# Gates of the last two parts taken from the first tokens' heads; another bank, another tail order, clearing moved

### What does this kernel compute?

```python
# x, ctx: (128, 64, 128); 16 heads of 8; 8 experts of rank 64; g_xattn, g_ffn are scalars
x = x + tanh(g_xattn[0]) * attention(layernorm(x), ctx, ctx)      # softmax over all 64 keys, biases, then Wo
h = layernorm(x)
gates = softmax of the two largest of h[:, 0, :] @ Wr.T           # by the first token of each batch
mid = einsum('blh,erh->belr', h, A)
out = einsum('belr,ehr->belh', mid, Bw)
x = x + tanh(g_ffn[0]) * (h + einsum('be,belh->blh', gates, out))
```

### What was edited?

The first tokens' heads of the last two parts are normalised ahead of the rest (first_heads), put through Wo together with the residual input for 8 tokens alone (first_inputs, first_outputs), and the second half's logits and rstd come from these (first_tokens, first_variances, rstd_of_first_tokens). Heads of the last part go to ps_x, not ps_o, so times_v(3) no longer waits for the residual of part 2; attention_out(2), x1_T(2) and spread_gates(0) follow it. oT has two buffers. In the loop query_scores stands ahead of x1_T. The tail has another order on PE, DVE and ACT, without its keep_warm calls, and mix 2 is taken by ACT. One keep_warm of 256 columns stands ahead of set_up. POOL's clearing of vb[0] goes to ACT, and centre_rows to DVE, ahead of the first statistics.

```diff
...
-        oT = sb("oT", [P, PART_TOK])
+        oT = each(sb, "oT", 2, [P, PART_TOK])
...
         def x1T_bank(p):
-            return ps_x if p >= LAST - 1 else ps_y
-
-        route = (ps_x, ps_z)
-
+            return (ps_y, ps_y, ps_o, ps_x)[p]
+
+
+        def o_bank(p):
+            return ps_x if p == LAST else ps_o
...
+        first_cols = s_bank(3)[:, 0:CB]
+        first_rows = s_bank(3)[0:CB, 16:16 + D]
+        logits_of = (ps_x[0:CB, 0:EXPERTS], ps_z[0:CB, PART_TOK:PART_TOK + EXPERTS])
+        gates_area = (s_bank(0)[:, 16:16 + CB], s_bank(3)[:, 256:256 + CB])
+
+
         mix_banks = (s_bank(0), s_bank(1), s_bank(2), ps_y[:])
-        y2_areas = tuple(bank[:, 0:PART_TOK] for bank in (s_bank(3), s_bank(1), ps_o, s_bank(0)))
...
-            def centre_rows():
-
-
-                pool.memset(centre_hc[:], -1.0 / D).then_inc(hc_ready, 1)
-                pool.wait_ge(hc_ready, 1)
-                own = ident[0:16, 0:16].rearrange("p (o h) -> p o h", o=1)
-                pool.tensor_scalar(centre_hc[:].rearrange("p c (k h) -> p (c k) h", h=16)[:, 0:HC * HC:HC + 1, :], own.to_broadcast([16, HC, 16]),
-                                   ones_col[0:16, 0:1], -1.0 / D, ALU.mult, ALU.add).then_inc(hc_ready, 1)
-                pool.tensor_copy(h_rows[:], own.to_broadcast([16, EXPERTS, 16])).then_inc(hc_ready, 1)
+            def rstd_of_first_tokens():
+                pool.wait_ge(var_first_ready, 1)
+                pool.tensor_scalar(var_eps_first[:], var_first[:], ones_col[0:CB, 0:1], EPS, ALU.mult, ALU.add).then_inc(var_eps_first_ready, 1)
+                pool.wait_ge(var_eps_first_ready, 1)
+                pool.tensor_tensor(rstd_first[:], var_eps_first[:], minus_half[0:CB, 0:1], ALU.pow).then_inc(rstd_first_ready, 1)
...
             rstd1_of(0)
-
-            pool.wait_ge(k_masked, GROUP_HEADS)
-            centre_rows()
-            clear_vb(0)
             rstd1_of(1)
...
-            clear_vb(1)
+            pool.memset(vb[1][:], 0.0).then_inc(vb_cleared[1], 1)
...
-            for p in range(1, PARTS):
-                rstd2_of(p)
-                pick_first_tokens(p)
-            for p in MOE[0]:
-                add_residual(p)
+            rstd2_of(1)
+            pick_first_tokens(1)
+            rstd_of_first_tokens()
+            add_residual(0)
+            rstd2_of(2)
+            add_residual(1)
+            rstd2_of(3)
...
+            def take_first_tokens():
+                act.wait_ge(x_first_filled, 1)
+                copy(x_first[:], first_cols, x_first_taken)
+
+            def first_variances():
+                act.wait_ge(rows_filled, 1)
+                nc.scalar.activation(squares[:], first_rows, ACT.Square, scale=D ** -0.5, accum_out=var_first[:]).then_inc(var_first_ready, 1)
...
+            copy(vb[0][:].rearrange("p m a c -> p (m a c)").rearrange("p (n c) -> p n c", n=2), warm[:, None, :].to_broadcast([P, 2, TOK]), vb_cleared[0])
...
-                else:
-                    take_expert_products(1)
-                take_x1T(p - 1)
+                    take_x1T(p - 1)
+            take_expert_products(1)
+            take_first_tokens()
+            first_variances()
             take_mix(0)
+            tangent(1)
+            take_x1T(LAST - 1)
             take_mix(1)
-            take_x1T(LAST)
-            tangent(1)
             for p in MOE[0]:
                 scale_result(p)
+            take_mix(2)
+            take_x1T(LAST)
             take_mix(3)
...
+
+            def centre_rows():
+
+
+                nc.vector.memset(centre_hc[:], -1.0 / D).then_inc(hc_ready, 1)
+                dve.wait_ge(hc_ready, 1)
+                own = ident[0:16, 0:16].rearrange("p (o h) -> p o h", o=1)
+                nc.vector.tensor_scalar(centre_hc[:].rearrange("p c (k h) -> p (c k) h", h=16)[:, 0:HC * HC:HC + 1, :], own.to_broadcast([16, HC, 16]),
+                                        -1.0 / D, None, ALU.add).then_inc(hc_ready, 1)
+                nc.vector.tensor_copy(h_rows[:], own.to_broadcast([16, EXPERTS, 16])).then_inc(hc_ready, 1)
...
-            def last_heads():
+            def first_heads():
 
                 dve.wait_ge(den_filled, PARTS)
-                for t in range(PART_TILES):
-                    tile = slice(P * t, P * t + P)
-                    nc.vector.reciprocal(rden[:, tile], den_area(LAST)[:, tile]).then_inc(rden_ready, 1)
-                    dve.wait_ge(rden_ready, PARTS + t)
-                    dve.wait_ge(o_filled, PARTS)
-                    nc.vector.tensor_tensor(oT[:, tile], ps_o[:, tile], rden[:, tile], ALU.mult).then_inc(o_normed, 1)
-
-            def last_residual():
+                nc.vector.reciprocal(rden_first[:], den_area(LAST)[:, 0:PART_TOK:SEQ]).then_inc(rden_first_ready, 1)
+                dve.wait_ge(rden_first_ready, 1)
+                dve.wait_ge(o_filled, PARTS)
+                nc.vector.tensor_tensor(o_first[:], o_bank(LAST)[:, 0:PART_TOK:SEQ], rden_first[:], ALU.mult).then_inc(o_first_ready, 1)
+
+            def last_sums(t):
+                dve.wait_ge(den_filled, PARTS)
+                tile = slice(P * t, P * t + P)
+                nc.vector.reciprocal(rden[:, tile], den_area(LAST)[:, tile]).then_inc(rden_ready, 1)
+
+            def last_heads(t):
+
+                dve.wait_ge(rden_ready, PARTS + t)
+                dve.wait_ge(o_filled, PARTS)
+                tile = slice(P * t, P * t + P)
+                nc.vector.tensor_tensor(oT[LAST % 2][:, tile], o_bank(LAST)[:, tile], rden[:, tile], ALU.mult).then_inc(o_normed, 1)
+
+            def last_residual(t):
                 dve.wait_ge(xc_ready, PARTS)
-                for t in range(PART_TILES):
-                    dve.wait_ge(y_filled, PARTS + t)
-                    nc.vector.tensor_tensor(x1[LAST][:, t, :], last_y(t), xc[LAST][:, t, :], ALU.add).then_inc(x1_ready, 1)
-                    dve.wait_ge(x1_ready, PARTS + t)
-                    last = nc.vector.bn_stats(stats2[LAST][:, t, :], x1[LAST][:, t, :])
-                last.then_inc(ln2_steps, 1)
-                finish_statistics(ln2_steps, LAST, stats2[LAST], mean_var2[LAST], var_eps2[LAST])
+                dve.wait_ge(y_filled, PARTS + t)
+                nc.vector.tensor_tensor(x1[LAST][:, t, :], last_y(t), xc[LAST][:, t, :], ALU.add).then_inc(x1_ready, 1)
+                dve.wait_ge(x1_ready, PARTS + t)
+                last = nc.vector.bn_stats(stats2[LAST][:, t, :], x1[LAST][:, t, :])
+                if t == PART_TILES - 1:
+                    last.then_inc(ln2_steps, 1)
+                    finish_statistics(ln2_steps, LAST, stats2[LAST], mean_var2[LAST], var_eps2[LAST])
...
-                dve.wait_ge(rst_filled, n + 1)
-                nc.vector.tensor_scalar(gw[n][:, 0:1], top[n][:, 1:2], top[n][:, 0:1], ps_x[0:CB, EXPERTS:EXPERTS + 1],
-                                        ALU.subtract, ALU.mult).then_inc(drop_ready, 1)
+                if n == 0:
+                    dve.wait_ge(rst_filled, 1)
+                    rstd = ps_x[0:CB, EXPERTS:EXPERTS + 1]
+                else:
+                    dve.wait_ge(rstd_first_ready, 1)
+                    rstd = rstd_first[:, 0:1]
+                nc.vector.tensor_scalar(gw[n][:, 0:1], top[n][:, 1:2], top[n][:, 0:1], rstd, ALU.subtract, ALU.mult).then_inc(drop_ready, 1)
...
-                nc.vector.scalar_tensor_tensor(gmix[n][:], route[n][:, 16:16 + CB].rearrange("p (b o) -> p b o", o=1).to_broadcast([P, CB, 16]),
+                nc.vector.scalar_tensor_tensor(gmix[n][:], gates_area[n].rearrange("p (b o) -> p b o", o=1).to_broadcast([P, CB, 16]),
                                                0.5, h16_mask[:, None, :].to_broadcast([P, CB, 16]), ALU.mult, ALU.mult).then_inc(gmix_ready, 1)
-
-            def take_mix(m):
-                dve.wait_ge(wmix_filled[m], 1)
-                dst, src = copy_of_mix(m)
-                nc.vector.tensor_copy(dst, src).then_inc(wmix_taken[m], 1)
...
             nc.vector.memset(warm[:], 0.0).then_inc(warm_ready, 1)
             masks()
+            centre_rows()
...
-            for p in range(1, PARTS):
+            for p in range(1, LAST):
                 row_max(p)
-                if p == LAST:
-                    top_two(0)
-                    drop(0)
                 normalise_heads(p - 1)
-                if p < LAST:
-                    mask_keys(p + 1, (0, 1))
-                    take_queries(p + 1)
-                else:
-                    gate_rows(0)
+                mask_keys(p + 1, (0, 1))
+                take_queries(p + 1)
                 residual(p - 1)
-                if p == LAST:
-                    own_gates(0)
                 statistics2(p - 1)
-            last_heads()
-            last_residual()
+            row_max(LAST)
+            top_two(0)
+            drop(0)
+            normalise_heads(LAST - 1)
+            gate_rows(0)
+            first_heads()
+            last_sums(0)
+            last_heads(0)
+            own_gates(0)
```

(178 more changed lines are left out.)

### Where does the old version spend its time?

The page is one execution under the profiler, slowest core; times in us unless marked ns, Lnnn a source line. Parts: engine busy times, 40 slices in busy tenths (PEclk is TensorE's granted clock), DMA queues, the critical chain, the costliest instruction groups (busy, mean ns, idle before and its releaser), DMA issues.

```text
span 59.9 us, 2613 instructions; the slowest of 8 cores (57.4 to 59.9 us)
## 1 busy us (share of the span) xinstructions
PE 52.1 (87%) x1105; PEld 34.7 (58%) x1105; DVE 43.2 (72%) x125; ACT 33.2 (55%) x75; POOL 22.4 (37%) x49
## 2 busy tenths in 40 slices
PE   2999989969999999969999999997979986879800
PEld 0326436748378676545776676874648965259500
DVE  1734949999299699995999976999674986434440
ACT  2723419953686937999647999249940332250300
POOL 4896089850003999933920005000014005072000
PEclk9999999996569999999999999999999999999995
DMA  0788895000000000000000000000000000004122
GB/s 0 166 232 183 197 275 177 1 0 11 0 0 11 5 0 11 0 0 0 16 0 11 0 0 0 11 0 11 0 0 0 11 0 0 0 0 159 33 87 88
DMA packets 2318, 2.54 MB, mean 42 GB/s; under 512 B 257, under 2 KB 2050, under 8 KB 2306
## 3 DMA queue, kind: packets, MB, share of 16 engines
q1 hardware_dynamic: 2162, 2.23, 13.3%
q10 hardware_dynamic: 144, 0.13, 1.1%
HBM read 1.84 MB, written 0.52 MB: 40 GB/s over the span
## 4 chain that ended last, share of the span: by engine, by line
PE 66%; DVE 17%; ACT 4%; POOL 4%; issue 4%; DVEq 0%; POOLq 0%
PE ps_s L823 6%; PE ps_s L799 5%; PE ps_x L728 5%; PE ps_o L860 4%; PE ps_z L751 4%; DVE s_top L580 4%; PE ps_y L902 3%; PE ps_o L854 3%; PE ps_s L932 3%; PE ps_s L955 3%; DVE rden L604 3%; PE ps_x L774 3%; POOL xn L290 3%; PE ps_y L763 2%; PE ps_o L869 2%
## 5 line engine op out<-in xcount | busy, mean ns | idle before, releaser
L580 DVE TENSOR_REDUCE s_top<-ps_s 128x16 f32<-128x1024 f32 x8 | 9.4, 1220 | 1.9 <-PE ps_s L799 1.9
L300 POOL TENSOR_TENSOR rstd<-var_eps,minus_half 128x2 f32<-128x2 f32 x4 | 2.8, 701 | 19.8 <-DVE var_eps L538 19.8
L411 ACT ACTIVATE qm<-qT,head_mask 128x256 f32<-128x256 f32 x16 | 6.8, 497 | 1.3 <-DVE qT L571 1.3
L436 ACT ACTIVATE wT<-ps_s 128x2048 f32<-128x2048 f32 x3 | 5.6, 1870 | 1.1 <-PE ps_s L834 1.1
L823 PE MATMUL ps_s<-qm,kT 32*64 32x128 f32 x256 | 5.9, 296 | 0.0
L860 PEld LDWEIGHTS ps_o<-wT,vb 128*32 128x32 f32 x256 | 4.8, 110 | 1.4
L285 POOL TENSOR_TENSOR rstd<-var_eps,minus_half 128x2 f32<-128x2 f32 x4 | 2.8, 712 | 6.5 <-DVE var_eps L538 6.4
L604 DVE RECIPROCAL rden<-ps_o 128x256 f32<-128x256 f32 x3 | 5.2, 1746 | 0.0
L860 PE MATMUL ps_o<-wT,vb 128*32 128x64 f32 x256 | 5.0, 219 | 0.0
L290 POOL TENSOR_SCALAR xn<-xt,mean_var,rstd 128x128 f32<-128x128 f32 x6 | 4.7, 796 | 0.4 <-POOL rstd L285 0.2
L799 PE MATMUL ps_s<-km,qT 32*64 32x256 f32 x128 | 4.5, 387 | 0.1
(11 more groups left out here) (143 smaller groups left out, 109.9 us busy)
## 6 DMA issues: line engine op xcount, KB each, us to landing
xt<-x_dram SPq DMA_DIRECT2D x4, 128.0 KB, 4.8
cT<-ctxT_dram SPq DMA_DIRECT2D x4, 128.0 KB, 4.7
out_dram<-res SPq DMA_DIRECT2D x4, 128.0 KB, 2.0
a_in<-a_dram SPq DMA_DIRECT2D x1, 256.0 KB, 4.4
bwT<-bwT_dram SPq DMA_DIRECT2D x1, 256.0 KB, 5.4
w_rest<-w_rest_dram SPq DMA_DIRECT2D x1, 132.5 KB, 4.0
w_qk<-w_qk_dram ACTq DMA_DIRECT2D x1, 129.0 KB, 3.4
rows<-rows_dram SPq DMA_DIRECT2D x1, 0.5 KB
```

The source lines that it names most:

```text
L411: nc.scalar.activation(qm[:, :, j2, a, :], qT[p % 2][:].rearrange("p (b q) -> p b q", b=PART_B), ACT.Copy, scale=head_mask[:, j:j + 1]).th ...
L436: nc.scalar.activation(wT[p % 2][:].rearrange("p g a q -> p (g a q)"), ps_s[:], ACT.Exp, scale=DH ** -0.5).then_inc(weights_ready, GROUP_P ...
L580: nc.vector.tensor_reduce(s_top[p % 2][:, t, :, 0:GROUP_HEADS], scores[:, :, t, :, :], AX_X, ALU.max).then_inc(s_max, 1)
```

### How long did it take before?

| | before |
|---|---|
| time, median of 3 | 61.66 us (61.1 to 63.4) |
| profiled execution's time | 61.64 us |
| its span, slowest core (core 6) | 59.9 us |
| spans of the eight cores | 57.8, 57.6, 57.5, 57.9, 59.8, 57.5, 59.9, 57.4 us |
| granted TensorE clock, cores 4 and 6 | 0.971, 0.960; the others 0.988 to 1.000 |
| busy: PE, PEld, DVE, ACT, POOL | 52.1, 34.7, 43.2, 33.2, 22.4 us |
| chain that ended last | PE 66%, DVE 17%, ACT 4%, POOL 4%, issue 4% |

### Did it help?

New time over old: 0.988, so faster.

| | before | after |
|---|---|---|
| time, median of 20 | 61.79 us (60.88 to 64.16) | 60.75 us (60.09 to 65.33) |
| ratio | 1 | 0.988 [0.984, 0.992] |
| profiled execution: its time, span of its slowest core | 61.64, 59.9 us | 60.80, 58.7 us |
| fastest core of the profiled execution | 57.4 us (core 7) | 56.8 us (core 1) |
| busy: PE, PEld, DVE, ACT, POOL | 52.1, 34.7, 43.2, 33.2, 22.4 us | 51.7, 36.6, 43.2, 35.0, 20.3 us |

A forecast was written before the change was run, and what follows sets the result against it. PE, with one chain it waits for, was taken to bound the kernel's end; 61.66 less 1.5 (tail) and 0.4 (loop) gave 59.8, put at 59.5 us for the clock. Range 57.6 to 61.2; faster by over 2% 0.68.

The forecast's parts named there:

- 1.9 us forecast as saved work: Whole kernel: 1.5 us off the tail and 0.4 us off the loop, taking 61.66 us to 59.8.
- times_v can start at about 42.4: Last part's times_v: with another bank it starts at about 42.4 us, not 44.20, and ends near 44.4, not 46.1.
- The first tokens' small products add some 0.9 us of PE: Tail, ahead of the first mix: the first tokens' small products cost some 0.9 us of PE, against times_v's earlier start.
- 0.8 was forecast: Start of mix_experts(0): about 46.9 us against 46.09, as DVE runs four steps in a row; 0.8 us lost.
- That gap closes: Tail, from near 51.2 us: PE's 2.2 us of only warming matmuls vanish, as second gates are ready by about 50.5.
- The 1.5: Whole tail: the last result would end near 56.0 us instead of 57.5, with x1_T(2) added; 1.5 us saved.
- x1_T leaves the place ahead of query_scores ... about 0.4 us: Loop: x1_T (0.41 us) no longer stands where PE waited for the residual; about 0.4 us saved.
- POOL's clearing ... gives about nothing net: Start: POOL's clearing moves to engines that are idle early; about nothing net gained.
- The earlier xn(1) and one more warming matmul may save: Clock fall at 14 to 16 us on cores 4 and 6, costing 2.3 us of span: may sometimes be avoided.
- The 0.3 us taken off for the clock: Whole kernel: the sum of 59.8 us was put at 59.5, since the clock fall at 14 to 16 us may sometimes be saved.
- The strongest way to a slower end: Start and tail: clearing on ACT and DVE delays first statistics and keys, in-order waits open gaps; about 62.9 us.

### Why was the prediction wrong?

**The main cause.** The change gains 1.2% because the tail of a core that keeps its clock got 1.22 us shorter, while the start and the loop gave 0.57 us back: its last result starts at 54.07 us instead of 54.72. The slowest core, which is the metric, has a fall of the clock (to half speed for a few us) on top of that before and after; in the traced executions its place moved from 14 us to 47 us. The forecast was 59.5 us; 60.75 was measured. Of the 1.9 us forecast as saved work, 0.65 came: 0.28 was missing in the tail, and 0.97 in start and loop, where 0.4 was to be saved and 0.57 was lost.

- **"times_v can start at about 42.4", since the last heads get another bank: held.** On cores that keep their clock it starts 1.30 us earlier, and counted from the products ahead of it the whole wait of 1.87 us is gone.
- **"The first tokens' small products add some 0.9 us of PE": too small by half.** On a core that keeps its clock they take 1.87 us: 0.98 for the eight passes that add the residual input, 0.32 and 0.22 for the output products, 0.35 for the rest. Each of the eight passes loads 128 x 128 weights for two columns, and the loads fill 0.97 of 1.05 us. Taking the eight passes away alone moved the last result by 1.00 us, so they lie wholly on the path. Mixing begins 1.9 us later, where 0.8 was forecast; 0.57 of that is inherited from the start and the loop.
- **"That gap closes", as the second gates hang on the first tokens alone: held.** Behind the first mix the path to the last result shrank from 10.73 to 8.18 us. That is more than the gap of 2.2 us: an attention output (0.36 us) moved ahead of the mix, and two waits of PE went too, for the last residual (0.28 us) and for the copy of its transpose (0.47). In all the tail was forecast at 1.5 us and measured at 1.22. The 1.5 was not the sum of its own terms: the gap of 2.2, less the 0.8 lost ahead of the first mix and the 0.44 of x1_T(2), makes 1.0. So that the total came near is in part luck: the small products were priced too low, and the waits behind the mix were left out.
- **"x1_T leaves the place ahead of query_scores ... about 0.4 us": the step that failed worst, with the wrong sign.** The saving was read at one wait, the residual's. A second one ends almost at once: the scores' banks are free only when ACT's exp ends, at 24.96 and 33.11 us with the new order. x1_T (0.37 to 0.41 us) had been filling that wait; behind the scores it is added. With the old order put back alone, times_v of part 2 starts 0.41 us earlier and the last result 0.38 earlier.
- **"POOL's clearing ... gives about nothing net": it costs 0.28 us at the first key scores.** DVE was idle only until x came (3.5 us), and centre_rows ran from 3.09 to 4.88 there, so the first normalised input came 1.0 us later. Part of it came back, as POOL was free for the second part's statistics. With centre_rows given back to POOL, at a place where POOL is idle, the last result came 0.53 us earlier and the time was 60.04 us. The new place had a second price: with centre_rows on DVE, PE was slowed at 7 to 11 us on 12 of the 40 cores traced, up to half speed, which put most of them 1.0 to 1.2 us over the fastest; with it on POOL this was seen on none of 24.
- **"The earlier xn(1) and one more warming matmul may save" the fall at 14 us: half right, and another fall took its place.** The falls at 14 us are gone from the traces, with the warming matmul and without it. With them went most of the executions in which a core's mean clock was 0.943 or less: 5 of 15 before, 1 of 20 after, and times above 63 us in 9 of 20 and 1 of 20. With the start and the loop as before and the tail alone changed, such a core was there in 5 of 6, and the time was 61.60 us, though an undisturbed core was 0.49 us faster than with the whole change. But in an ordinary execution falls at 44 to 50 us came instead, with the first tokens' passes. With the eight narrow passes left out none was seen there, and the time was 59.08 us, 1.67 under the changed kernel (1.4 by the ratios to before), of which 1.00 is their length; with wide warming matmuls of 1.19 us in their place none was seen either, although all behind came later. In both of these kernels the slowest core is about 1.2 us over the fastest (median of four executions), against 1.65 us with the change. The 0.3 us taken off for the clock did not show: of the 1.2%, or 0.74 us, 0.65 is the gain of a core that keeps its clock.

The Trainium skill, TensorE: Matmul & The Clock Gate (Part 1, What's actually happening), says that a gate passes on all or half of the array's clock pulses by how busy the array has lately been, and names two levels, 1.2 and 2.4 GHz. The traces agree on the levels: the falls go to 0.50 of full speed. The profile's busy time did not announce the fall in the tail: PE counts as busy for 2.00 of 2.00 us through the small products, at 44 to 46 us, right before the clock falls.

The strongest way to a slower end that was named had two halves, first statistics held back by the clearing on ACT and DVE, and new gaps from the tail's in-order waits. The first came and the second did not. centre_rows on DVE did hold back the first statistics, by 1.0 us, of which 0.28 was left at the first key scores. The tail's in-order waits opened no large gap: PE stands idle for 0.24 us ahead of the second gates' spreading and for 0.30 us ahead of the first expert output, and hardly else.

### What carries over to other kernels?

When an instruction is moved ahead of another in an engine's queue, list all waits of the one that now comes first: moving work out of a wait gains nothing if a second wait ends at the same time, and costs the moved work's own length (here 0.4 us). Price a narrow float32 matmul by its weight load, not by its columns: eight passes of two columns took 0.98 us. And where the slowest core is the metric, compare the undisturbed cores for the mechanism and look separately at where the clock falls, since a change that shortens the path can bring a fall of its own: here one of about 1.9 us, in a kernel whose undisturbed path got 0.65 us shorter.

### What did the runs show of the hardware?

- The clock often falls on single cores of a die: within one execution core 3 has a span of 58.7 us and core 2 57.0, with the same program. Three places were seen, with these spans over the fastest core of the trace: at 7 to 11 us 1.0 to 1.2 us, at 12 to 18 us 1.4 to 2.5, at 44 to 50 us 1.5 to 2.1. Which core falls changes from run to run.
- The granted clock did not show every slowed core. At 7 to 11 us core 7 of the changed kernel is recorded at 1.00, but its pair of 512-column matmuls took 1.06 us, as on core 5 at a recorded 0.50, where core 4's took 0.59; its span is 57.8 us against 57.0.
- Eight float32 passes with two moving columns hold PE for 0.98 us and were followed by falls on one to four cores of each of five traces; 1.19 us of 512-column bf16 matmuls at the same place were not, in one trace.
- POOL's clearing holds up small DVE work. Adding epsilon for the second part took 0.89 us on DVE before, ending just behind POOL's clearing of vb (8.89 to 9.83), and 0.17 us after, when POOL had nothing to clear. The reverse came with the change: the 16 x 128 write in centre_rows took 0.78 us on DVE, from 4.03 to 4.81, while POOL cleared bw_diag from 3.78 to 4.72; on POOL it had taken 0.36. The Trainium skill, SBUF — State Buffer (Who interferes with whom), says that DVE in its two-port modes and GpSimd contend for one pair of ports, and that the one that comes second is fully blocked. These rows agree: DVE ends within 0.1 us of POOL both times.
